# Self-attention scores: the two score matmuls of a head on different 32-row groups

## The chip, the cores and the metric

The kernel runs on one core of a Trainium2 chip. The metric is the device time of one execution in microseconds (us). TensorE (PE in the profile, PEld for its weight loads) multiplies matrices and writes PSUM; VectorE (DVE), ScalarE (ACT) and GpSimd (POOL) work on tiles of 128 partitions; SyncE (SP) issues nearly all DMAs of this kernel. Every engine runs its own instructions in program order and meets the others through semaphores.

## The reference

Four blocks follow one another on x of 2 x 1024 x 256: three cross-attentions on a context of 77 rows (the third with an MLP), and then a transformer block with quantised self-attention, quantised cross-attention and a gated MLP. The change touches the self-attention of the last block alone (16 heads of width 16, 1024 keys, no mask):

```
def _fq(x, delta, zp, n_bits):
    xi = _round_ste(x / delta) + zp
    xq = jnp.clip(xi, 0.0, 2.0 ** n_bits - 1.0)
    return (xq - zp) * delta

q = (x @ wq).reshape(b, n, H, DH).transpose(0, 2, 1, 3)
k = (ctx @ wk).reshape(b, m, H, DH).transpose(0, 2, 1, 3)
v = (ctx @ wv).reshape(b, m, H, DH).transpose(0, 2, 1, 3)
sim = jnp.einsum('bhid,bhjd->bhij', _fq(q, dq, 128.0, 8), _fq(k, dk, 128.0, 8)) * SCALE
attn = jax.nn.softmax(sim, axis=-1)
out = jnp.einsum('bhij,bhjd->bhid', _fq(attn, dw, 0.0, 8), _fq(v, dv, 128.0, 8))
...
h1 = _ln(x, ln1_g, ln1_b)
x = _attn(h1, h1, a1_wq, a1_wk, a1_wv, a1_wo, a1_bo, d_q1, d_k1, d_v1, d_w1) + x
```

## The kernel before

The 2048 rows of x are 16 tiles of 128 (T = 16, 8 of each batch) and 4 chunks of 512 (NCH = 4, CB = 2 of each batch). The stages run one after another: the three cross-attentions as one software pipeline, the MLP by chunks, the projections of the self-attention by chunks (`qkv_chunk`), the self-attention by heads, the cross-attention of the last block, the gated MLP by chunks.

**Projections.** For each chunk TensorE makes queries, keys and values in six PSUM banks (L748, L752), ScalarE reads each bank into a staging tile (L1007), and VectorE rounds and clips it (L1287) and writes the integers: queries as bf16 to `QT1` (L1293), keys twice to `KM[0]` and `KM[1]` (L1290, L1291), values to `V1`. `QT1` and `KM` hold one row of partitions for each of 128 of the 256 dimensions, and 2048 columns of queries or keys. In `KM[0]` the odd heads are zeroed and in `KM[1]` the even ones, so that one matmul may contract over the 32 partitions of two heads and get the score of one. On VectorE the first and the last chunk are written out, and the two between are the body of a hardware loop (`dve_chunks`). Each finished piece raises the semaphore `a_q`, 6 in a chunk: queries 2, keys 2, values 2.

**Self-attention.** There are 256 steps k, one for each tile t and head h. For each one:

- PE `sa_scores` (L770): two matmuls, one for each 512 keys of the batch (c = 0, 1), both from the same 32 partitions (`rows_of`, group j = h % 8 // 2), into the two banks of `SC[k % 3]`. It waits until the exponential of step k - 3 has read that buffer (`sa_exp`).
- DVE `sa_max` (L1303): the row maximum over 1024 scores. After it in VectorE's order stands the reciprocal of step k - 1 (L1309), which waits for that step's exponential.
- ACT `sa_exponentials`: scales the maximum (L1015), then the exponential over 1024 scores with its row sum (L1019).
- POOL `sa_round` (L463): probabilities times 255, rounded to a byte.
- SP: a DMA transpose of the bytes (L341), 4 buffers.
- PE `sa_values` (L780) of step k - 6, which waits for that transpose: 8 matmuls of 16 columns.

Once a tile, its heads being done, the output goes through a copy on ACT (L1025, at h = 6 of the next tile), two transposes on PE (L788, h = 9), a copy on ACT (L1029, h = 9), the output projection on PE (L794, h = 13, between that step's scores and values), the residual on DVE (L1314, h = 13) and its statistics (L1182, L1185, h = 14). L1314 stands in VectorE's order behind the reciprocal of its step, and ahead of the next step's maximum.

**DMA.** All DMAs of these stages are issued by SP in program order. After the third cross-attention's input SP waits for the end of the MLP (`m_yp`), issues the 2 MB load of the last MLP's weights `FW1` into `big` (L335), which the last stage alone reads, and then goes into the 256 transposes.

Of the kernel before, what the change touches and what calls it, by code (L numbers as in the profile page):

```python
# [26 lines left out]
BF16 = mybir.dt.bfloat16  # L27
# [4 lines left out]
P = 128  # L32
B, S, D, H, M = 2, 1024, 256, 16, 77
HD = D // H
DC = D // P
HH = H // DC
T = B * S // P
TB = S // P
CT = 4
R = CT * P  # L40
# [39 lines left out]
def program(nc, a, out, scratch):  # L80
    with ExitStack() as ctx:
# [100 lines left out]
        shift = sb("shift", [P, T])  # L182

        et_all = ET_space[:].rearrange("p g n -> p (g n)")
        EX = spare.rearrange("p (i n) -> p i n", i=SAB)

        E4 = [E[:, 0, :], E[:, 1, :], spare[:, 0:H * M], spare[:, H * M:2 * H * M]]
# [20 lines left out]
        def signal(name):  # L208
            if name not in names:
                names[name] = sem(name)  # L210
            return names[name]
# [66 lines left out]
        def _(sp):  # L278
# [47 lines left out]
            for c in range(NCH):  # L326
# [3 lines left out]
                if h == CB - 1:  # L330
                    sp.wait_ge(signal("at_out"), 16 * (c + 1))
                    sp.dma_start(A2[:, b * TB:(b + 1) * TB, :], srow[b]).then_inc(signal("a2_in"), 16)

            sp.wait_ge(signal("m_yp"), T)
            sp.dma_start(FW1, a["L3_xattn_ff_w1"].rearrange("(k p) n -> p k n", p=P)).then_inc(s_in["wbig"], 16)  # L335
            for k in range(T * H):
# [146 lines left out]
        def _(pe):  # L483
# [278 lines left out]
            def sa_scores(k):  # L762
                t, h = divmod(k, H)
                half, j, u = h // HH, h % HH // 2, h % 2
                rows_of = slice(j * 2 * HD, (j + 1) * 2 * HD)
                if k >= len(SC):
                    pe.wait_ge(signal("sa_exp"), k - len(SC) + 1)
                for c in range(2):
                    at = t // TB * S + c * 512
                    mm = pe.matmul(SC[k % len(SC)][:, c, :], QT1[rows_of, half, t * P:(t + 1) * P], KM[u][rows_of, half, at:at + 512],  # L770
                                   start=True, stop=True)
                mm.then_inc(signal("sa_sp"), 1)

# [280 lines left out]
        def _(dve):  # L1054
# [189 lines left out]
            def dve_chunks(emit):  # L1244
                emit(0)
                with dve.Fori(1, NCH - 1) as n:
                    emit(n)
                emit(NCH - 1)
# [21 lines left out]


            def qkv_chunk(n):
                if not isinstance(n, int):
                    dve.wait_ge(signal("m_x"), T)
                    dve.wait_ge(signal("rstd"), 8)
                if not (isinstance(n, int) and n == NCH - 1):
                    qkv_input(n + 1)
                for u in range(3 * DC):
                    i, h = u // DC, u % DC
                    dve.wait_ge(signal("a_rd"), n * 6 + u + 1)  # L1280
                    st = stage(u)
                    if i < 2:
                        dst, odd = [x[:, h, n * R:(n + 1) * R] if isinstance(n, int) else x[:, h, bass.ds(n * R, R)] for x in (KM if i else (QT1, QT1))]
                    else:
                        t = n * CT + 2 * h
                        dst = (V1[:, t:t + 2, :] if isinstance(t, int) else V1[:, bass.ds(t, 2), :]).rearrange("p t d -> p (t d)")
                    v.tensor_scalar(st, st, -ROUND, -128.0, ALU.add, ALU.max).then_inc(signal("a_cl"), 1)  # L1287
                    dve.wait_ge(signal("a_cl"), n * 6 + u + 1)
                    if i == 1:
                        v.tensor_scalar(dst, st, 127.0, parity[:, 0:1], ALU.min, ALU.mult)  # L1290
                        v.tensor_scalar(odd, st, 127.0, parity[:, 1:2], ALU.min, ALU.mult).then_inc(signal("a_q"), 1)  # L1291
                    else:
                        v.tensor_scalar(dst, st, 127.0, None, ALU.min).then_inc(signal("a_q"), 1)  # L1293

            dve_chunks(qkv_chunk)

            dve.wait_ge(signal("a_q"), 6 * NCH)
            def sa_max(k):
# [69 lines left out]
```

## Time and profile before

| | us |
|---|---|
| time, median of 3 runs | 1247.24 (1246.63 to 1248.14) |
| profiled execution | 1245.92 |
| its span | 1244.2 |
| DVE busy | 791.1 (64%) |
| ACT busy | 734.0 (59%) |
| PE busy | 1061.8 (85%) |
| POOL busy | 572.2 (46%) |

The span is the time from the first to the last instruction that the profiler recorded; 1.7 us of the execution lie around it. Shares are over the whole span, in which the stages have different limits, so the stage of the self-attention is read by itself below. Its 256 steps are alike but for the tile's end, and the timeline of one tile shows all of it.

### The profile page before, as it was taken

The page shows a single profiled execution, that of the slowest core. Times are in us where ns is not written, and L with a number is a line of the kernel's source. Part 1 is how long each engine was busy: PE and PEld are TensorE (multiplying, and loading weights), DVE is VectorE, ACT ScalarE, POOL GpSimd, SP SyncE. Part 2 cuts the span into 40 slices and gives each one's busy share as a digit, 9 for nine tenths or more (in the row PEclk, how much of TensorE's full clock was granted, in tenths as well). Part 3 has the DMA queues.
Part 4 walks back from the last instruction along what each step waited for, and adds up shares of the span by engine and source line. Part 5 has one row for each costly group of instructions (what it writes and reads, how often), then busy time and mean ns, then how long its engine had stood idle before and what let it go on. Part 6 is the DMA issues. An engine that isn't in the chain of part 4 may idle for free.

```text
span 1244.2 us, 21487 instructions
## 1 busy us (share of the span) xinstructions
PE 1061.8 (85%) x8007; PEld 615.0 (49%) x8007; DVE 791.1 (64%) x1168; ACT 734.0 (59%) x1432; POOL 572.2 (46%) x509
## 2 busy tenths in 40 slices
PE   4898966899899998788888898888984766899998
PEld 3676745677666665232333333333332544465565
DVE  2887885888612135788888888888872999412211
ACT  3665645666522224799999989999982564311110
POOL 3445543775300010477777777777774764100000
PEclk8998988999999999755555555555556786899999
DMA  5520001110000010498999898999890000000000
GB/s 169 142 67 7 6 5 48 40 52 2 2 1 1 0 68 0 77 170 153 158 165 158 162 158 156 159 163 162 159 159 17 1 1 1 1 17 1 17 17 17
DMA packets 298976, 88.89 MB, mean 71 GB/s; under 512 B 283067, under 2 KB 297341, under 8 KB 298621
## 3 DMA queue, kind: packets, MB, share of 16 engines
q1 hardware_dynamic: 298877, 87.58, 36.8%
q8 instruction: 61, 1.00, 0.3%
q14 instruction: 38, 0.31, 0.1%
HBM read 15.68 MB, written 4.19 MB: 16 GB/s over the span
## 4 chain that ended last, share of the span: by engine, by line
PE 47%; ACT 24%; DVE 14%; issue 8%; POOL 3%; DMA 2%; SPq 2%; DVEq 0%; POOLq 0%; ACTq 0%
ACT hT L1019 16%; PE MP L699 9%; PE SP L821 9%; PE SP L720 4%; PE MP L588 4%; PE MP L644 4%; ACT nms L1015 3%; DVE nmx L1303 3%; DVE sm L1161 3%; DVE mx L1145 3%; PE SP L748 2%; PE TP L624 2%; PE MP L794 2%; PE SP L770 2%; PE MP L658 2%
## 5 line engine op out<-in xcount | busy, mean ns | idle before, releaser
L463 POOL TENSOR_SCALAR E<-hT,rrec,inv 128x1024 uint8<-128x1024 f32 x256 | 306.2, 1196 | 156.4 <-DVE rrec L1309 149.3
L1303 DVE TENSOR_REDUCE nmx<-SP 128x1 f32<-128x1024 f32 x171 | 208.7, 1222 | 8.6 <-PE SP L770 7.2
L1019 ACT ACTIVATE hT<-SP,nms,sim_scale 128x1024 f32<-128x1024 f32 x171 | 205.8, 1203 | 5.6
L780 PEld LDWEIGHTS MP<-V,A 128*128 128x128 f16 x2048 | 78.9, 106 | 204.5 <-DMA A<-E 102.8
L1145 DVE TENSOR_REDUCE mx<-SP 128x16 f32<-128x1232 f32 x64 | 91.5, 1430 | 75.4 <-PE SP L605 47.4
L388 POOL TENSOR_TENSOR E<-E,rec 128x1232 f32<-128x1232 f32 x32 | 72.0, 2248 | 87.6 <-DVE rec L1166 69.9
L821 PE MATMUL SP<-XT,big 128*128 128x512 f32 x256 | 110.6, 593 | 1.5 <-ACT XT L890 1.5
L780 PE MATMUL MP<-V,A 128*128 128x16 f16 x2048 | 97.9, 177 | 12.7 <-DMA A<-E 12.5
L388 POOL TENSOR_TENSOR hT<-hT,rec 128x1232 f32<-128x1232 f32 x32 | 71.9, 2248 | 79.9 <-DVE rec L1166 62.9
L1303 DVE TENSOR_REDUCE nmx<-TP 128x1 f32<-128x1024 f32 x85 | 103.8, 1221 | 3.7 <-PE TP L770 3.7
L1019 ACT ACTIVATE hT<-TP,nms,sim_scale 128x1024 f32<-128x1024 f32 x85 | 102.3, 1203 | 2.8
L770 PE MATMUL SP<-A,kq 32*128 32x512 bf16 x172 | 88.1, 613 | 16.1 <-ACT hT L1019 14.9
L770 PE MATMUL SP<-kq 32*128 32x512 bf16 x170 | 87.1, 613 | 16.2 <-ACT hT L1019 14.0
L1045 ACT ACTIVATE QT<-SP,cols 128x512 f32<-128x512 f32 x32 | 22.0, 687 | 121.0 <-PE SP L821 121.0
L1015 ACT ACTIVATE nms<-nmx,sim_scale 128x1 f32<-128x1 f32 x256 | 72.9, 285 | 24.7 <-DVE nmx L1303 24.7
L644 PE MATMUL MP<-ET,kq 128*32 128x128 f32 x1632 | 62.6, 281 | 25.4 <-ACT ET L925 15.3
L1309 DVE RECIPROCAL rrec<-rsum 128x1 f32<-128x1 f32 x256 | 41.6, 162 | 63.6 <-ACT hT L1019 63.5
L821 PEld LDWEIGHTS SP<-XT,big 128*128 128x128 f32 x256 | 48.6, 190 | 61.2 <-issue 55.9
L925 ACT ACTIVATE ET<-TP 128x512 f32<-128x512 f32 x144 | 70.3, 527 | 13.6 <-PE TP L624 11.4
L1334 DVE SCALAR_TENSOR_TENSOR hT<-SP,cols,QT 128x512 f32<-128x512 f32 x32 | 24.0, 750 | 80.5 <-PE SP L821 80.2
L644 PEld LDWEIGHTS MP<-ET,kq 128*32 128x32 f32 x1632 | 50.0, 112 | 36.0 <-issue 25.6
L379 POOL TENSOR_SCALAR ms<-mv 128x8 f32<-128x8 f32 (+1 forms) x5 | 1.0, 204 | 141.3 <-DVE mv L1185 71.6
(204 smaller groups left out, 1942.7 us busy)
## 6 DMA issues: line engine op xcount, KB each, us to landing
A<-E SPq DMA_TRANSPOSE x256, 3.3
X<-in_x SPq DMA_DIRECT2D x4, 512.0 KB, 7.9
big<-in_L_xattn_W SPq DMA_DIRECT2D x2, 1024.0 KB, 9.6
scratch<-AT SPq DMA_DIRECT2D x4, 512.0 KB, 2.9
A<-scratch SPq DMA_DIRECT2D x2, 1024.0 KB, 5.3
big<-in_L_xattn_ff_w SPq DMA_DIRECT2D x1, 2048.0 KB, 9.4
out<-X SPq DMA_DIRECT2D x4, 512.0 KB, 2.9
w_L_xattn_ff_w<-in_L_xattn_ff_w SPq DMA_DIRECT2D x1, 1024.0 KB, 10.3
```

The lines of the kernel that those rows point to most:

```text
L388: g.tensor_tensor(e, e, rec[:, t % 2, :].unsqueeze(2).broadcast_to((P, H, M)), ALU.mult).then_inc(L.s("rn"), 1)
L463: g.tensor_scalar(RN_low[:, i, :], EX[:, i, :], rrec[:, i:i + 1], inv[:, 3:4], ALU.mult, ALU.mult).then_inc(signal("sa_rn"), 1)
L644: mm = pe.matmul(MP[j * TS:(j + 1) * TS, 0, h * P:(h + 1) * P], L.vb[0:w, b, PARTS.index((c, p)), :], (ET16 if L.quant else ET)[0:w, c * P ...
L699: mm = pe.matmul(MP[:, j % 2, 0:D], hT[:, k, j * P:(j + 1) * P], w[:, k, :], start=k == 0, stop=k == F2 // P - 1)
L770: mm = pe.matmul(SC[k % len(SC)][:, c, :], QT1[rows_of, half, t * P:(t + 1) * P], KM[u][rows_of, half, at:at + 512], start=True, stop=True)
L780: mm = pe.matmul(MP[:, t % 2, h * HD:(h + 1) * HD], PF[:, k % SAB, c, :], V1[:, t // TB * TB + c, h * HD:(h + 1) * HD], start=c == 0, stop ...
L821: mm = pe.matmul(SP[:, 2 * (f % 2) + half, :], FW1[:, k, half * F2 + f * P:half * F2 + (f + 1) * P], XT[:, k, :], start=k == 0, stop=k == ...
L925: s.activation(ET[:, g * 4 * P:g * 4 * P + w], TP[:, g % 2, 0:w], ACT.Copy).then_inc(L.s("et"), 1)
L1015: s.activation(nms[:, i:i + 1], nmx[:, i:i + 1], ACT.Copy, scale=sim_scale[:, 0:1]).then_inc(signal("sa_nms"), 1)
L1019: s.activation(EX[:, i, :], SC[k % len(SC)].rearrange("p a n -> p (a n)"), ACT.Exp, bias=nms[:, i:i + 1], scale=sim_scale[:, 0:1], accum_o ...
L1145: v.tensor_reduce(m.rearrange("p (j v) -> p j v", j=NJ), src, AX, ALU.max).then_inc(L.s("mx"), 1)
L1303: v.tensor_reduce(nmx[:, i:i + 1], SC[k % len(SC)].rearrange("p a n -> p (a n)"), AX, ALU.max, negate=True).then_inc(signal("sa_max"), 1)
```

## The change

The two matmuls of a step now take different 32-row groups. For the first 512 keys nothing changes (group j). For the later 512 keys of each batch the keys stand in `KM` with the two halves of 64 partitions exchanged, so that group j's dimensions lie in group (j + 2) % 4, and the matmul takes its queries from `QR`, a copy of `QT1` with the halves exchanged.

The exchange is done by DMA (`swap_halves`: two DMAs, each moves 64 partitions). For each chunk SP waits for its queries and keys (`a_q`) and exchanges the queries into `QR` (in the space of `ET`, unused between the two cross-attention stages). In the second chunk of each batch VectorE writes the keys to `KS` (in the space of two weights that are no longer used), and SP exchanges them into `KM`: 2 DMAs in chunks 0 and 2, 6 in chunks 1 and 3, 16 in all. The semaphores `sa_swap0` and `sa_swap1` count them for each batch; PE waits for them before the first scores of each batch, and VectorE's last chunk waits for `sa_swap0` before it writes `KS` again. VectorE's loop over chunks is now written out in full.

```
+        QR = et_all.bitcast(BF16).rearrange("p (k n) -> p k n", k=DC)
+        KS = [W[n][:].rearrange("p k n -> p (k n)").bitcast(BF16).rearrange("p (k n) -> p k n", k=DC) for n in ("L0_xattn_Wq", "L0_xattn_Wo")]
...
+            def swap_halves(dst, src, done):
+
+                for lo, hi in ((0, P // 2), (P // 2, 0)):
+                    sp.dma_start(dst[lo:lo + P // 2], src[hi:hi + P // 2]).then_inc(signal(done), 16)
+
+            for n in range(NCH):
+                sp.wait_ge(signal("a_q"), 6 * n + 2 * DC)
+                cols_of = slice(n * R, (n + 1) * R)
+                swap_halves(QR[:, :, cols_of], QT1[:, :, cols_of], f"sa_swap{n // CB}")
+                if n % CB == CB - 1:
+                    for u in range(2):
+                        swap_halves(KM[u][:, :, cols_of], KS[u], f"sa_swap{n // CB}")
             sp.wait_ge(signal("m_yp"), T)
             sp.dma_start(FW1, a["L3_xattn_ff_w1"].rearrange("(k p) n -> p k n", p=P)).then_inc(s_in["wbig"], 16)
...
             def sa_scores(k):
                 t, h = divmod(k, H)
                 half, j, u = h // HH, h % HH // 2, h % 2
-                rows_of = slice(j * 2 * HD, (j + 1) * 2 * HD)
+                if k % (TB * H) == 0:
+                    pe.wait_ge(signal(f"sa_swap{t // TB}"), 16 * 2 * (CB + 2))
                 if k >= len(SC):
                     pe.wait_ge(signal("sa_exp"), k - len(SC) + 1)
-                for c in range(2):
-                    at = t // TB * S + c * 512
-                    mm = pe.matmul(SC[k % len(SC)][:, c, :], QT1[rows_of, half, t * P:(t + 1) * P], KM[u][rows_of, half, at:at + 512],
+                for c, q in enumerate((QT1, QR)):
+                    at, group = t // TB * S + c * 512, (j + 2 * c) % NJ
+                    rows_of = slice(group * 2 * HD, (group + 1) * 2 * HD)
+                    mm = pe.matmul(SC[k % len(SC)][:, c, :], q[rows_of, half, t * P:(t + 1) * P], KM[u][rows_of, half, at:at + 512],
                                    start=True, stop=True)
...
             def qkv_chunk(n):
-                if not isinstance(n, int):
+                if n == 1:
                     dve.wait_ge(signal("m_x"), T)
                     dve.wait_ge(signal("rstd"), 8)
...
-                    if i < 2:
-                        dst, odd = [x[:, h, n * R:(n + 1) * R] if isinstance(n, int) else x[:, h, bass.ds(n * R, R)] for x in (KM if i else (QT1, QT1))]
+                    if i == 0:
+                        dst = QT1[:, h, n * R:(n + 1) * R]
+                    elif i == 1 and n % CB == CB - 1:
+                        if n >= CB:
+                            dve.wait_ge(signal("sa_swap0"), 16 * 2 * (CB + 2))
+                        dst, odd = [x[:, h, :] for x in KS]
+                    elif i == 1:
+                        dst, odd = [x[:, h, n * R:(n + 1) * R] for x in KM]
...
-            dve_chunks(qkv_chunk)
+            for n in range(NCH):
+                qkv_chunk(n)
```

On SP, between the last cross-attention of the first pipeline and the output, the queue before reads as follows (`big` is the space of `FW1`, `A<-E` the transposes):

```order
L329 DMA scratch<-AT 128x2x512 x2
L332 DMA A<-scratch 128x8x256
L335 DMA big<-in_L_xattn_ff_w 128x2x2048
L341 DMA_TRANSPOSE A<-E 128x8x128 x256
L345 DMA out<-X 128x4x256 x4
```

And after (`ET<-kq` are the queries' exchanges, `kq<-w_...Wq` and `A<-w_...Wo` those of the keys from `KS`; chunks 0 and 1 stand in the first three rows of them, 2 and 3 in the other three):

```order
L331 DMA scratch<-AT 128x2x512 x2
L334 DMA A<-scratch 128x8x256
L339 DMA ET<-kq 64x2x512 x4
L339 DMA kq<-w_L_xattn_Wq 64x2x512 x2
L339 DMA A<-w_L_xattn_Wo 64x2x512 x2
L339 DMA ET<-kq 64x2x512 x4
L339 DMA kq<-w_L_xattn_Wq 64x2x512 x2
L339 DMA A<-w_L_xattn_Wo 64x2x512 x2
L349 DMA big<-in_L_xattn_ff_w 128x2x2048
L355 DMA_TRANSPOSE A<-E 128x8x128 x256
L359 DMA out<-X 128x4x256 x4
```

The load of `FW1` now stands behind all sixteen exchanges, and so behind the keys of the last chunk, right ahead of the first transpose.

On PE, the first scores of the self-attention before (three steps whose buffers are free, then the first that wait for an exponential):

```order
L770 MATMUL SP<-kq 128x512 [waits a_q,a_rd]
L770 MATMUL SP<-kq 128x512
L770 MATMUL SP<-A2,kq 128x512 x2
L770 MATMUL TP<-kq 128x512 x2
L770 MATMUL SP<-A2,kq 128x512 [waits sa_exp]
L770 MATMUL SP<-A2,kq 128x512
```

And after (`ET` is the space of `QR`):

```order
L786 MATMUL SP<-kq 128x512 [waits sa_swap0,a_q,a_rd]
L786 MATMUL SP<-kq,ET 128x512
L786 MATMUL SP<-A2,kq 128x512
L786 MATMUL SP<-A2,ET 128x512
L786 MATMUL TP<-kq 128x512
L786 MATMUL TP<-kq,ET 128x512
L786 MATMUL SP<-A2,kq 128x512 [waits sa_exp]
L786 MATMUL SP<-A2,ET 128x512
```

The count and the order of the matmuls are the same; each second one has other operands, and the first waits for one semaphore more (so does the first of the second batch, for `sa_swap1`).

## Rows read from the trace of the kernel before

**Rows 1.** Two windows: us; PE, PEld, DVE, ACT, POOL busy; PEclk, DMA share, GB/s.
```profile
455.80:507.40 51.60, 44.93 (x152) 26.80 (x152) 30.22 (x70) 22.99 (x30) 3.93 (x3) 1.00 0.12 41
507.40:937.00 429.60, 371.94 (x2642) 132.54 (x2642) 346.39 (x557) 393.01 (x799) 316.93 (x272) 0.50 0.91 158
```

**Rows 2.** Waits from 520 to 940 us: us in total, times, longest us.
```profile
ACT nms L1015 <- DVE nmx L1303: 21.7, 32, 1.5
...
DVE nmx L1303 <- PE SP L770: 7.2, 11, 0.7
...
DVE nmx L1303 <- PE TP L770: 3.7, 5, 0.7
```

**Rows 3.** Timeline of one tile's end: start us, us, engine, line, what, [idle before].
```profile
711.75 1.03 PE L770 MATMUL TP<-A,kq 32*128 32x512 bf16 x2 [0.17 <-ACT hT L1019]
...
712.71 2.08 PE L794 MATMUL MP<-w_L_xattn_a_wo,OT 128*128 128x256 f32 x4
...
713.32 1.22 DVE L1303 TENSOR_REDUCE nmx<-TP 128x1 f32<-128x1024 f32 x1
713.43 1.20 ACT L1019 ACTIVATE hT<-SP,nms,sim_scale 128x1024 f32<-128x1024 f32 x1
...
714.83 0.42 DVE L1314 TENSOR_TENSOR X<-MP,X 128x256 f32<-128x256 f32 x1
...
714.92 1.03 PE L770 MATMUL SP<-kq 32*128 32x512 bf16 x2
714.94 1.20 ACT L1019 ACTIVATE hT<-TP,nms,sim_scale 128x1024 f32<-128x1024 f32 x1
...
715.99 1.22 DVE L1303 TENSOR_REDUCE nmx<-SP 128x1 f32<-128x1024 f32 x1 [0.73 <-PE SP L770]
...
717.24 0.29 ACT L1015 ACTIVATE nms<-nmx,sim_scale 128x1 f32<-128x1 f32 x1 [1.01 <-DVE nmx L1303]
...
717.57 1.20 ACT L1019 ACTIVATE hT<-SP,nms,sim_scale 128x1024 f32<-128x1024 f32 x1
...
719.23 0.29 ACT L1015 ACTIVATE nms<-nmx,sim_scale 128x1 f32<-128x1 f32 x1 [0.36 <-DVE nmx L1303]
...
719.56 1.20 ACT L1019 ACTIVATE hT<-SP,nms,sim_scale 128x1024 f32<-128x1024 f32 x1
```

**Rows 4.** Timeline, the first scores: matmuls of steps 0 (SP) and 2 (TP).
```profile
507.48 0.37 PE L770 MATMUL SP<-kq 32*128 32x512 bf16 x1 [1.88 <-DVE V L1293]
507.50 0.39 PE L770 MATMUL TP<-kq 32*128 32x512 bf16 x1
507.70 0.37 PE L770 MATMUL SP<-kq 32*128 32x512 bf16 x1
```

**Rows 5.** DMA issues of the page: KB each, us from issue to landing.
```profile
A<-E SPq DMA_TRANSPOSE x256, 3.3
...
big<-in_L_xattn_ff_w SPq DMA_DIRECT2D x1, 2048.0 KB, 9.4
```

**Rows 6.** SP's issue time of two lines, from their lists: ns min/median/max.
```profile
L308 SPq DMA_DIRECT2D kq<-VS x75: 637/811/1463, 18.2 to 159.7; - x75
...
L329 SPq DMA_DIRECT2D scratch<-AT x4: 359/362/511, 189.9 to 255.7; - x4
```

**Rows 7.** Timeline, from the last keys to the first values of the self-attention.
```profile
503.86 0.48 DVE L1291 TENSOR_SCALAR A<-AT,parity 128x512 bf16<-128x512 f32 x1
...
513.97 5.65 SPq L341 DMA_TRANSPOSE A<-E  x4
...
517.89 0.38 PE L780 MATMUL MP<-V,A 128*128 128x16 f16 x8
...
518.44 1.03 PE L770 MATMUL SP<-A,kq 32*128 32x512 bf16 x2 [0.17 <-ACT hT L1019]
```

**Rows 8.** Lists of lines 1303 and 1019: duration ns min/median/max, first and last start.
```profile
L1303 DVE TENSOR_REDUCE nmx<-SP x171: 1203/1222/1225, 508.2 to 929.8; 128x1 f32<-128x1024 f32 x171
...
L1019 ACT ACTIVATE hT<-SP,nms,sim_scale x171: 1203/1203/1205, 511.0 to 931.4; 128x1024 f32<-128x1024 f32 x171
```

More of the change, by code:

```diff
@@ L1272, in qkv_chunk @@
             def qkv_chunk(n):
-                if not isinstance(n, int):
+                if n == 1:
                     dve.wait_ge(signal("m_x"), T)
                     dve.wait_ge(signal("rstd"), 8)
-                if not (isinstance(n, int) and n == NCH - 1):
+                if n < NCH - 1:
                     qkv_input(n + 1)
@@ L1281, in qkv_chunk @@
                     st = stage(u)
-                    if i < 2:
-                        dst, odd = [x[:, h, n * R:(n + 1) * R] if isinstance(n, int) else x[:, h, bass.ds(n * R, R)] for x in (KM if i else (QT1, QT1))]
+                    if i == 0:
[6 more added lines that the diff above has]
+                        dst, odd = [x[:, h, n * R:(n + 1) * R] for x in KM]
                     else:
                         t = n * CT + 2 * h
-                        dst = (V1[:, t:t + 2, :] if isinstance(t, int) else V1[:, bass.ds(t, 2), :]).rearrange("p t d -> p (t d)")
+                        dst = V1[:, t:t + 2, :].rearrange("p t d -> p (t d)")
                     v.tensor_scalar(st, st, -ROUND, -128.0, ALU.add, ALU.max).then_inc(signal("a_cl"), 1)
```

## The prediction

> **What bounds the kernel now.** I first read the windows view by stage: the self-attention holds 429.6 of the 1244.2 us, and ScalarE is busy in 393.0 of them, more than any other engine; TensorE runs at its lower clock level there (granted 0.50, so 1.2 of 2.4 GHz) [rows 1]. Then the timeline of one tile, to see what the other 36 us are. In the even part of a tile one exponential starts 1.51 us after the other (713.43 and 714.94) [rows 3]: 1.20 for itself and 0.31 for the scaled maximum ahead of it, with no wait. There ScalarE is the bound, and scores that come sooner are worth nothing. At a tile's end two steps are longer: from 714.94 to 717.57, 2.63 us, and on to 719.56, 1.99 [rows 3]. That is 1.12 and 0.48 us of lost ScalarE time. The list of waits says who is late: ScalarE waits 21.7 us for the maximum, in 32 waits, two a tile; and VectorE waits 10.9 us for scores (7.2 + 3.7) in 16 waits, one a tile [rows 2].
>
> The first long step, followed back: the maximum of that step starts at 715.99 after 0.73 us idle, since its scores (714.92, 1.03 long) end only at 715.95. They are late because PE was in the output projection (712.71 to 714.79), which itself had to follow the scores of the step before (711.75 to 712.78) [rows 3]. So two pairs of scores with one projection between them lie in a row on the path. The second long step is VectorE's own: ScalarE waits 0.36 for a maximum (at 719.23) ahead of which the tile's statistics stand in VectorE's order, with no wait for PE [rows 3].
>
> **The pair of matmuls.** Before, a pair takes 1.03 us: one matmul, and 0.43 later the other. That is how two on one row group behave. How two on different groups behave the trace shows by chance at the first scores: steps 0 and 2 belong to different groups, and the first matmul of step 2 starts at 507.50, 0.02 after that of step 0, while the second one of step 0, on its own group, waits until 507.70; the two side by side take 0.37 and 0.39, no longer than alone [rows 4]. That is 512 columns into different banks, as in the changed pair, though at the full clock. At the lower clock I take the same: a pair of 1.03 - 0.43 + 0.02 = 0.62 us, 0.41 less. From both sides: 0 less if the overlap fails, 0.43 if it is perfect; that a pair becomes longer than two in a row rows 4 exclude.
>
> The Trainium skill (TensorE: Matmul & The Clock Gate, section Part 3, packing small matmuls) gives 3.07 times for four 512-column matmuls on four row groups rather than 4. If a pair paid as much as that, 4 / 3.07 = 1.30 lengths of a matmul, it would be an estimated 0.8 us, and the sum below some 4 us poorer; no row here shows such a loss, and rows 4 show nearly none.
>
> **What a tile gains.** The two pairs on the path bring the late scores 2 x 0.41 = 0.82 us forward, to an end at 715.13. VectorE can't use all of it: its residual (L1314) runs from 714.83 to 715.25 [rows 3]. So the maximum starts at 715.25 in place of 715.99, and its wait of 0.73 goes; what is late next is the residual, which leaves about 0.4 of the 1.12. The second loss of 0.48 stays, since the statistics stay. This holds in each of the 15 tiles whose residual falls among later scores, and the sum of the waits is in the list: 10.9 us in 16 [rows 2]. I take it whole: **-10.9**. From the other side: if a pair saves less than about 0.37, the gain is twice that saving in each tile, down to nothing.
>
> **What the start gains.** The first maximum waits for both matmuls of step 0, the second of which starts 0.20 after it could [rows 4]: **-0.2**.
>
> **The exchanges.** 16 DMAs on SP's queue. Those of chunks 0 to 2 run in the projections, where the DMA engines are busy 0.12 of the time [rows 1], and the waits for `sa_swap0` (PE at the start, VectorE in chunk 3) are for exchanges of chunks 0 and 1: the youngest is two chunks old, 2 x 12.9 us (51.6 / 4), less a landing of a few us. What follows the wait on VectorE is the rest of chunk 3 and on PE all of the self-attention, so that cover must hold. `sa_swap1` is asked for at step 128, some 200 us after its transfers. VectorE writes as many pieces of the same shape as before, only elsewhere. Its written-out loop takes no time from the path, PE being busy 44.9 of the 51.6 us of that stage [rows 1]. Cost 0; bounds -0.5 to +0.5 for the loop.
>
> **The load moved.** The 2 MB of `FW1` went out at the end of the MLP; now it stands behind the last exchange, and the transposes behind it. The last keys are done at 503.86 + 0.48 = 504.34 [rows 7]. SP then issues 6 exchanges. The trace has no DMA of 64 x 2 x 512 bf16; the nearest rows are an issue of 0.36 us (L329) and one of 0.81 (L308, of scattered 64-byte pieces) [rows 6]. So `FW1` is issued between 506.5 and 509.2, and 9.4 later [rows 5] lands between 515.9 and 518.6. The first transpose goes out at 513.97 and lands 3.3 later, 517.3 [rows 5, 7]. At the lower end it is not touched. At the upper end, were it to begin only behind `FW1`, it would land at 518.6 + 3.3 = 521.9. Its reader is the values matmul at 517.89 (0.38 long), behind which the scores of step 7 are queued (518.44) [rows 7]. VectorE asks for a step's scores 1.57 us after they start (711.75, maximum at 713.32) [rows 3], here at 520.0; with 0.62 for a pair and 0.38 for the values, a landing until about 519.0 costs nothing. Hence 0 to 2.9 us, once. I take 0, since the exchanges move rows of 1 KB and are nearer to L329. A loss below nothing is excluded: nobody waited for `FW1`.
>
> **Sum.** -10.9 - 0.2 = -11.1 from the profiled execution's 1245.92 (span 1244.2 and 1.7 around it) gives 1234.8. The median of the runs is 1.3 above that execution, and the difference is carried over: 1247.2 - 11.1 = **1236.1 us**, 0.9% faster.
>
> **Rivals.**
> - *The gain is there in part.* The overlap is worse at the lower clock, or the moved load delays the first transposes. A pair 0.25 shorter instead of 0.41 gives 15 x 0.50 = 7.5; 2.9 for the load leaves 8.2 of 11.1. The one gives 1239.5, the other 1239.0, both 1242.4. For it: DMA is busy 0.91 of the self-attention [rows 1], and no row shows an overlapped pair at this clock. Against it: rows 4.
> - *No change, 1247.* ScalarE is the bound, or the two matmuls don't overlap after all. For it: ScalarE's 393 of 429.6 us [rows 1]. Against it: the 0.73 idle ahead of one maximum a tile, named as PE's, and ScalarE's 1.01 right behind it [rows 3]. The Trainium skill says that row tiling speeds up TensorE but not what reads PSUM (TensorEngine Tiling (Array Packing), section Performance Considerations, PSUM Bottleneck); by that rule alone the whole gain is lost, and the trace agrees for 13 or 14 steps of 16, not for the tile's end.
> - *Slower.* Two matmuls now write two PSUM banks at once while VectorE and ScalarE read others. If that stretches the readers, it does so in all 256 steps. The maximum takes 1203 to 1225 ns and may already show 22 ns for one writer; the exponential, the bound, takes 1203 to 1205 whatever PE does [rows 8]. Another 22 ns on the exponential would cost 256 x 0.022 = 5.6 us; from 11.1 / 256 = 43 ns a step on it outweighs the gain. At 60 ns the time is 1247.2 - 11.1 + 15.4 = 1251.5. Against it: the exponential's spread of 2 ns.
> - *Faster still.* TensorE returns to its upper level in the self-attention. Then the projection halves too, but the maximum is held by the residual and gains nothing more; only the last tile's projection, 2.1 us with nobody beside it, and its transposes gain, about 1.4: 1234.7. Against it: the clock stayed at 0.50 with PE busy 372 of 429.6 us [rows 1], and now PE is busy less.
>
> **How the numbers follow.** Forecast 0.72, with its own range 1234.5 to 1239; in part 0.12; no change 0.08; slower 0.04; faster still 0.04. The range is 1233.5 to 1242: below, the upper clock and a loop of 0.5; above, most of the partial case. A difference of 0.2% (2.5 us) is what a measurement of this kernel can tell from none. Faster by more than that: 0.72 + 0.12 + 0.04 = 0.88; within it 0.08; slower 0.04.
>
> **What would show it.** A pair of scores in the timeline of 0.6 to 0.65 us and not 1.03, its second matmul 0.02 behind the first; VectorE's waits for scores gone from some 11 us to under 1; ScalarE's waits for the maximum from 21.7 to about 11, still two a tile; the step after the residual at 1.9 in place of 2.63, the one after the statistics at 1.99 still; the even steps at 1.51; the self-attention stage near 418 us; `FW1` landing before 517. The prediction is wrong if pairs stay at 1.03, if the maximum after the residual still waits for PE, if the even steps are longer than 1.51, or if the first values stand past 519 for a transpose.

## The result and the profile after

The changed kernel takes 1233.04 us (median of 4 runs, 1231.45 to 1233.69), the kernel before on the same chip 1246.93 (1245.86 to 1248.14): a ratio of 0.9886 [0.9869, 0.9904], 13.9 us faster. The forecast of 1236.1 had the direction and the mechanism; the gain is a quarter larger than the 11.1 that I worked out, and the time lies half a microsecond below the range. The profiled execution took 1233.69 us, its span is 1232.0.

In the changed kernel's numbering the scores are L786, the maximum L1326, the reciprocal L1332, the residual L1337, the scaled maximum L1031, the exponential L1035, the values L796, the projection L810, the statistics L1198 and L1201.

The windows view again first, cut at the same events as [rows 1] (columns as there):

```profile
457.20:508.80 51.60, 44.93 (x152) 26.80 (x152) 30.08 (x71) 23.00 (x30) 3.93 (x3) 1.00 0.14 33
508.80:925.10 416.30, 270.80 (x2642) 126.71 (x2642) 344.88 (x557) 392.97 (x799) 318.05 (x272) 0.50 0.97 169
```

The self-attention went from 429.6 to 416.3 us. TensorE does the same 2642 matmuls in 270.8 us busy rather than 371.9, at the same lower clock level (0.50); ScalarE's 393.0 are unchanged, so it is simply busy for a larger share of the stage. The projections before it take the same 51.6 us, but begin 1.4 us later, after stages which the change doesn't touch; so the profiled executions differ by 12.2 us where the stage gained 13.3. Such a shift need be no effect of the change: over the twelve kernels of this document the first exponential of the self-attention stands anywhere from 510.8 to 512.5 us (511.0 before, 512.5 in e6, which differs from it only behind that point).

The timeline of the same tile's end (columns as in [rows 3]):

```profile
707.32 0.16 DVE L1332 RECIPROCAL rrec<-rsum 128x1 f32<-128x1 f32 x1 [0.21 <-ACT hT L1035]
707.34 0.60 PE L786 MATMUL TP<-A,kq 32*128 32x512 bf16 x1 [0.59 <-ACT hT L1035]
707.35 0.60 PE L786 MATMUL TP<-A,ET 32*128 32x512 bf16 x1
707.40 1.23 DVE L1326 TENSOR_REDUCE nmx<-SP 128x1 f32<-128x1024 f32 x1
...
707.88 2.07 PE L810 MATMUL MP<-w_L_xattn_a_wo,OT 128*128 128x256 f32 x4
...
710.08 0.60 PE L786 MATMUL SP<-kq 32*128 32x512 bf16 x1
710.09 0.60 PE L786 MATMUL SP<-kq,ET 32*128 32x512 bf16 x1
...
710.35 0.16 DVE L1332 RECIPROCAL rrec<-rsum 128x1 f32<-128x1 f32 x1 [0.21 <-ACT hT L1035]
710.43 0.42 DVE L1337 TENSOR_TENSOR X<-MP,X 128x256 f32<-128x256 f32 x1
710.53 1.20 ACT L1035 ACTIVATE hT<-TP,nms,sim_scale 128x1024 f32<-128x1024 f32 x1
...
710.77 1.22 DVE L1326 TENSOR_REDUCE nmx<-SP 128x1 f32<-128x1024 f32 x1
...
712.01 0.29 ACT L1031 ACTIVATE nms<-nmx,sim_scale 128x1 f32<-128x1 f32 x1 [0.19 <-DVE nmx L1326]
712.14 0.43 DVE L1198 BATCH_NORM_STATS2 bst<-X 128x6 f32<-128x256 f32 x1
...
712.34 1.20 ACT L1035 ACTIVATE hT<-SP,nms,sim_scale 128x1024 f32<-128x1024 f32 x1
...
714.00 0.29 ACT L1031 ACTIVATE nms<-nmx,sim_scale 128x1 f32<-128x1 f32 x1 [0.36 <-DVE nmx L1326]
...
714.33 1.21 ACT L1035 ACTIVATE hT<-SP,nms,sim_scale 128x1024 f32<-128x1024 f32 x1
```

The two matmuls of a pair start together and end together after 0.60 us; before, a pair took 1.03. The step after the residual, 710.53 to 712.34, is 1.81 us (2.63 before), the one after the statistics, to 714.33, is 1.99 as before. VectorE's maximum (710.77) no longer waits for scores, which had ended at 710.69. It starts 0.34 after the residual starts, while the residual's row still runs to 710.85.

Of the waits from 520 to 930 us, those on the chain ScalarE, VectorE, PE come down to one line (us in total, times, longest); the two lines of VectorE waiting for scores [rows 2] are gone:

```profile
ACT nms L1031 <- DVE nmx L1326: 8.3, 30, 0.4
```

Two waits in each of 15 tiles are left, 0.19 and 0.36 us in the tile above, both for VectorE.

The start, to be read against [rows 4] (the pairs of steps 0 and 2, and the first maximum):

```profile
508.90 0.37 PE L786 MATMUL SP<-kq 32*128 32x512 bf16 x1 [1.84 <-issue]
...
508.90 0.38 PE L786 MATMUL SP<-kq,ET 32*128 32x512 bf16 x1
...
508.91 0.38 PE L786 MATMUL TP<-kq 32*128 32x512 bf16 x1
...
508.92 0.39 PE L786 MATMUL TP<-kq,ET 32*128 32x512 bf16 x1
...
509.40 1.23 DVE L1326 TENSOR_REDUCE nmx<-SP 128x1 f32<-128x1024 f32 x1 [0.60 <-PE TP L786]
```

Four matmuls on four row groups run side by side here, at the upper clock level (granted 1.00), none longer than 0.39 us.

And the DMAs that the change adds or moves: from the page's list of issues (KB, us to landing), then SP's issue time of one exchange line (ns min/median/max) and of the load:

```profile
big<-in_L_xattn_ff_w SPq DMA_DIRECT2D x1, 2048.0 KB, 8.8
```

```profile
L339 SPq DMA_DIRECT2D ET<-kq x8: 590/608/732, 466.7 to 506.5; - x8
```

```profile
L349 SPq DMA_DIRECT2D big<-in_L_xattn_ff_w x1: 597/597/597, 509.7 to 509.7; - x1
```

An exchange holds SP for 0.61 us, between the two rows by which I bounded it [rows 6]. The load goes out at 509.7 and lands 8.8 later, at 518.5, which is past my 517 even without the 1.4 us of the later start (517.1). It does delay the first transposition: that one, issued at 515.2, lands 4.2 us later (by the list of its line), where the kernel before has 3.3 and e4, with the load ahead, 3.4. The first values wait for it:

```profile
519.48 0.38 PE L796 MATMUL MP<-V,A 128*128 128x16 f16 x8 [0.72 <-DMA A<-E]
```

Less the 1.4 us of the later start this is 518.1, still under the 519 up to which I had reckoned it free, and no step between two exponentials is longer for it.

### The profile page after: what moved, and what is told of

It is laid out like the page before. It is cut to its first block, busy times and chain, and to the rows that moved or that the text cites. A ratio compares the mean times of both kernels' runs of the same rounds, so it can differ in the third digit from the quotient of the medians.

```text
span 1232.0 us, 21452 instructions
## 1 busy us (share of the span) xinstructions
PE 962.7 (78%) x8007; PEld 610.3 (50%) x8007; DVE 789.8 (64%) x1168; ACT 734.3 (60%) x1432; POOL 574.2 (47%) x509
## 4 chain that ended last, share of the span: by engine, by line
PE 45%; ACT 25%; DVE 14%; issue 8%; POOL 4%; DMA 2%; SPq 2%; DVEq 0%; POOLq 0%; ACTq 0%
ACT hT L1035 17%; PE MP L713 9%; PE SP L837 9%; PE SP L734 4%; PE MP L602 4%; PE MP L658 4%; ACT nms L1031 4%; DVE nmx L1326 3%; DVE sm L1177 3%; DVE mx L1161 3%; PE SP L762 2%; PE TP L638 2%; PE MP L672 2%; PE SP L619 2%; PE MP L810 2%
## 5 line engine op out<-in xcount | busy, mean ns | idle before, releaser
L1035 ACT ACTIVATE hT<-SP,nms,sim_scale 128x1024 f32<-128x1024 f32 x171 | 205.9, 1204 | 5.7
L1326 DVE TENSOR_REDUCE nmx<-SP 128x1 f32<-128x1024 f32 x171 | 208.8, 1222 | 0.7 <-PE TP L786 0.6
L796 PEld LDWEIGHTS MP<-V,A 128*128 128x128 f16 x2048 | 79.1, 107 | 135.0 <-DMA A<-E 97.7
L796 PE MATMUL MP<-V,A 128*128 128x16 f16 x2048 | 98.3, 177 | 27.7 <-DMA A<-E 26.6
L1035 ACT ACTIVATE hT<-TP,nms,sim_scale 128x1024 f32<-128x1024 f32 x85 | 102.4, 1204 | 2.9
L1326 DVE TENSOR_REDUCE nmx<-TP 128x1 f32<-128x1024 f32 x85 | 103.8, 1221 | 0.0
L786 PE MATMUL SP<-A,kq 32*128 32x512 bf16 x86 | 51.6, 600 | 45.0 <-ACT hT L1035 45.0
L1332 DVE RECIPROCAL rrec<-rsum 128x1 f32<-128x1 f32 x256 | 41.6, 163 | 63.8 <-ACT hT L1035 63.8
L1031 ACT ACTIVATE nms<-nmx,sim_scale 128x1 f32<-128x1 f32 x256 | 73.0, 285 | 11.1 <-DVE nmx L1326 11.1
L786 PE MATMUL SP<-kq 32*128 32x512 bf16 x85 | 51.0, 600 | 35.6 <-ACT hT L1035 32.7
L941 ACT ACTIVATE ET<-TP 128x512 f32<-128x512 f32 x144 | 70.4, 528 | 13.5 <-PE TP L638 11.3
```

The source lines that it names most:

```text
L786: mm = pe.matmul(SC[k % len(SC)][:, c, :], q[rows_of, half, t * P:(t + 1) * P], KM[u][rows_of, half, at:at + 512], start=True, stop=True)
L796: mm = pe.matmul(MP[:, t % 2, h * HD:(h + 1) * HD], PF[:, k % SAB, c, :], V1[:, t // TB * TB + c, h * HD:(h + 1) * HD], start=c == 0, stop ...
L941: s.activation(ET[:, g * 4 * P:g * 4 * P + w], TP[:, g % 2, 0:w], ACT.Copy).then_inc(L.s("et"), 1)
L1031: s.activation(nms[:, i:i + 1], nmx[:, i:i + 1], ACT.Copy, scale=sim_scale[:, 0:1]).then_inc(signal("sa_nms"), 1)
L1035: s.activation(EX[:, i, :], SC[k % len(SC)].rearrange("p a n -> p (a n)"), ACT.Exp, bias=nms[:, i:i + 1], scale=sim_scale[:, 0:1], accum_o ...
L1326: v.tensor_reduce(nmx[:, i:i + 1], SC[k % len(SC)].rearrange("p a n -> p (a n)"), AX, ALU.max, negate=True).then_inc(signal("sa_max"), 1)
```

## The experiments

For all kernels one sum is read from the timeline: the time from the first exponential of the self-attention to the last, 255 steps. At 1.512 us a step it would be 385.6; what is over falls to particular steps of a tile. "Copies" are the steps after h = 5 and 8, in which ScalarE itself has a copy more, "residual" and "statistics" the steps behind these two on VectorE, and what remains are steps that a late transpose or PE made longer.

| kernel | first to last exponential | copies | residual | statistics | rest | time, median (range) | ratio to before |
|---|---|---|---|---|---|---|---|
| before | 420.3 | 9.5 | 17.2 | 7.5 | 0.5 | 1246.93 (1245.86 to 1248.14) | |
| after | 407.0 | 9.6 | 4.5 | 7.2 | 0.2 | 1233.04 (1231.45 to 1233.69) | 0.9886 [0.9869, 0.9904] |
| e1, one group | 420.4 | 9.5 | 17.6 | 7.4 | 0.4 | 1246.65 (1245.04 to 1249.68) | 0.9994 [0.9983, 1.0005] |
| e2, two pairs a tile | 407.2 | 9.5 | 4.5 | 7.4 | 0.2 | 1232.81 (1232.31 to 1235.10) | 0.9888 [0.9866, 0.9910] |
| e3, all but these two | 419.1 | 9.5 | 16.9 | 7.4 | -0.1 | 1245.17 (1243.31 to 1249.58) | 0.9981 [0.9967, 0.9994] |
| e4, load first | 407.0 | 9.6 | 4.5 | 7.2 | 0.2 | 1232.68 (1231.63 to 1233.61) | 0.9881 [0.9859, 0.9902] |
| e5, maximum ahead | 408.5 | 9.6 | 5.2 | 6.6 | 1.6 | 1236.11 (1234.27 to 1239.84) | 0.9920 [0.9903, 0.9936] |
| e6, before, maximum ahead | 427.5 | 10.0 | 18.9 | 6.7 | 6.4 | 1255.56 (1254.64 to 1256.16) | 1.0067 [1.0054, 1.0080] |
| e7, e5 with split projection | 402.9 | 9.6 | 0.4 | 4.8 | 2.5 | 1228.90 (1227.90 to 1234.75) | 0.9865 [0.9845, 0.9885] |
| e8, split projection alone | 406.8 | 9.5 | 4.6 | 7.2 | 0.0 | 1233.60 (1233.28 to 1235.26) | 0.9895 [0.9880, 0.9910] |
| e9, statistics under copies | 401.0 | 11.1 | 4.5 | 0.0 | -0.2 | 1228.67 (1227.20 to 1230.83) | 0.9860 [0.9840, 0.9879] |
| e10, end cleared | 397.7 | 11.1 | 0.2 | 0.1 | 0.8 | 1224.97 (1224.45 to 1226.01) | 0.9830 [0.9816, 0.9844] |

(In e5 to e7 the statistics act one step later; their row counts that step. In e9 and e10 the step after h = 6 is counted with the copies. The ratio is to runs of the kernel before on the same chip as the kernel's own.)

**e1, everything but the other groups.** The exchanges, the moved load and the written-out loop stay; both matmuls use the first group again.

```
-                for c, q in enumerate((QT1, QR)):
-                    at, group = t // TB * S + c * 512, (j + 2 * c) % NJ
+                for c, q in enumerate((QT1, QT1)):
+                    at, group = t // TB * S + c * 512, j
```

> All of the change stands (exchanges, moved load, written-out loop), but both matmuls of a pair take one row group again; the scores of the later keys are then computed from the wrong dimensions, and the work is the same. Theory A (the whole gain comes from pairs side by side, and counts only around the output projection): the time of the kernel before, 1246.9, at most 1 us more for the moved load; step after the residual 2.63 us again, VectorE's waits for scores about 11 us again. Rival B (2 to 3 us of the gain come from the exchanges, the moved load or the loop): 1244 to 1245.

Measured 1246.65, a ratio of 0.9994. The waits from 520 to 930 us are those of before [rows 2]:

```profile
ACT nms L1031 <- DVE nmx L1326: 20.6, 29, 1.5
DVE nmx L1326 <- PE SP L786: 7.7, 11, 0.7
DVE nmx L1326 <- PE TP L786: 3.7, 5, 0.7
```

So the whole gain comes from the row groups, and all that was added around them costs less than this measurement can tell.

**e2, two pairs a tile.** Different groups only in steps 13 and 14 of the tiles after the first, 30 of 256 pairs.

```
+                pair = t > 0 and h in (LAG + 8, LAG + 9)
+                for c, q in enumerate((QT1, QR if pair else QT1)):
+                    at, group = t // TB * S + c * 512, (j + 2 * c * pair) % NJ
```

> Pairs on different row groups only in the heads 13 and 14 of the tiles 1 to 15, the one ahead of the output projection and the one behind it: 30 of 256 pairs; in the others the later keys' scores are taken from the wrong dimensions. Theory A: 15 x 0.82 = 12.3 us of the gain, so about 1234.6, down to 1233.2 if the uneven long steps (1.4 us in all in the profile of before) go with them. Rival C (the gain is spread over all pairs): 30/256 of 13.9 us, 1245.3.

Measured 1232.81: the whole gain. The same stretch of waits has, of these three lines, only this one:

```profile
ACT nms L1032 <- DVE nmx L1327: 8.6, 30, 0.6
```

**e3, the other 226 pairs.** The same edit with `pair = not (...)`.

> The complement: pairs on different row groups everywhere but in the heads 13 and 14 of the tiles 1 to 15, where the later keys' scores are taken from the wrong dimensions. Theory A: 0.2 us at the start and at most 1.4 us of uneven steps, so 1245.3 to 1246.7, the step after the residual at 2.63. Rival C: 226/256 of 13.9 us, 1234.7.

Measured 1245.17. VectorE waits for scores as before; the steps after the residual are 2.63 again. Between e1 and e3 the stage loses 1.24 us (420.38 to 419.14), all of it in steps that had been uneven. One of these in the kernel before, where a late transpose holds the values and the scores behind them:

```profile
579.05 0.39 PE L780 MATMUL MP<-V,A 128*128 128x16 f16 x8 [0.69 <-DMA A<-E]
579.37 1.03 PE L770 MATMUL SP<-A,kq 32*128 32x512 bf16 x2
...
580.33 2.07 PE L794 MATMUL MP<-w_L_xattn_a_wo,OT 128*128 128x256 f32 x4
...
582.02 1.20 ACT L1019 ACTIVATE hT<-SP,nms,sim_scale 128x1024 f32<-128x1024 f32 x1
...
584.86 0.29 ACT L1015 ACTIVATE nms<-nmx,sim_scale 128x1 f32<-128x1 f32 x1 [1.54 <-DVE nmx L1303]
...
585.18 1.20 ACT L1019 ACTIVATE hT<-SP,nms,sim_scale 128x1024 f32<-128x1024 f32 x1
```

That step took 3.17 us and not 2.63 (582.02 to 585.18, with rounding), since PE came late to the projection. That with shorter pairs PE has caught up by then is my reading of e3's steps, which are even; no run takes this cause by itself.

**e4, the load first.** The 2 MB load goes out ahead of the exchanges again, as it did before.

```
+            sp.wait_ge(signal("m_yp"), T)
+            sp.dma_start(FW1, a["L3_xattn_ff_w1"].rearrange("(k p) n -> p k n", p=P)).then_inc(s_in["wbig"], 16)
...
             for n in range(NCH):
...
-            sp.wait_ge(signal("m_yp"), T)
-            sp.dma_start(FW1, a["L3_xattn_ff_w1"].rearrange("(k p) n -> p k n", p=P)).then_inc(s_in["wbig"], 16)
```

> The changed kernel with the 2 MB load issued ahead of the exchanges, as before the change; the computation is complete. The profile of the changed kernel shows the first transpose landing 4.2 us after its issue in place of 3.3, with the load landing 3.3 us after that issue. Theory A (the shorter pairs cover that delay): 1233.0, within 0.3, and the first transpose at 3.3. Rival D (the moved load costs up to its 0.9 us or more): 1232.1 or less.

Measured 1232.68, which can't be told from the changed kernel (1231.63 to 1233.61 against 1231.45 to 1233.69), and the same 407.0 from the first exponential to the last. The first transposition lands 3.4 us after its issue, not 4.2: the delay was the load's, and no exponential came later by it, in e1 with its pairs of 1.03 us neither.

Then the tile's end: what holds the 0.30 and 0.48 us that are left in each tile, and in particular what held the maximum behind the residual, of which I had misjudged the start.

**e5 and e6, the maximum one step ahead.** In VectorE's order the maximum of step k + 1 stands ahead of the reciprocal of step k - 1; e5 is the changed kernel, e6 the one before.

```
+            sa_max(0)
             for k in range(T * H + H):
-                if k < T * H:
-                    sa_max(k)
+                if k + 1 < T * H:
+                    sa_max(k + 1)
                 if 1 <= k <= T * H:
                     sa_reciprocal(k - 1)
```

> The changed kernel, with VectorE's maximum of step k + 1 issued ahead of the reciprocal of step k - 1, and so ahead of the residual and the statistics too. The step after the statistics (1.99) should fall to 1.51, 15 x 0.48 = 7.2 us. About the step after the residual (1.81) the two readings differ. A, the one of my prediction: the residual, ahead of the maximum in VectorE's order, holds it, so this step falls to 1.51 as well, another 15 x 0.30 = 4.5 us, and the time is 1233.0 - 11.7 = 1221.3 us. B: the scores of that step, behind the projection on PE, end at 710.69 and hold the maximum (710.77) by themselves, so the step stays between 1.7 and 1.8, and the time is 1224.5 to 1226. C: the reciprocals now stand behind a maximum of 1.22 us, the rounding and the transposes come later, and PE's values wait for them ahead of the scores: the gain is lost, 1233 or more.

> The kernel before, with the same edit of VectorE's order. The step after the statistics should fall from 1.99 to 1.51 (7.2 us). If the two pairs and the projection in a row on PE set the step after the residual, as I take it, that step stays at about 2.6 with VectorE waiting for scores, and the time is 1247.2 - 7.2 = 1240 us. If VectorE's order alone was the cause, both go and it comes to about 1247.2 - 24 = 1223 us, and the overlap of the two matmuls would have been one of two ways to the same gain.

Measured 1236.11 and 1255.56: both slower than without the edit, by 3.1 and 8.4 us (of e5's 3.1, 1.5 lie between the first exponential and the last; the rest I can't place, and its runs scatter by 5.6). A and B fell; C is what the trace shows. In e5, in the tile's middle:

```profile
706.13 0.39 PE L796 MATMUL MP<-V,A 128*128 128x16 f16 x8 [0.69 <-DMA A<-E]
...
706.63 0.60 PE L786 MATMUL SP<-kq 32*128 32x512 bf16 x1
...
707.27 1.22 DVE L1326 TENSOR_REDUCE nmx<-SP 128x1 f32<-128x1024 f32 x1 [0.49 <-PE SP L786]
...
708.41 0.15 DVE L1332 RECIPROCAL rrec<-rsum 128x1 f32<-128x1 f32 x1
...
708.67 1.20 POOL L477 TENSOR_SCALAR E<-hT,rrec,inv 128x1024 uint8<-128x1024 f32 x1 [0.58 <-DVE rrec L1332]
```

The reciprocal stands behind a maximum that waits for scores; the rounding on POOL waits for the reciprocal (0.58), the values for a transposition that was issued later (0.69 on PE; at the median it goes out 3.6 us after the step's exponential starts, against 2.8 in the changed kernel), and the scores stand behind the values. So VectorE's wait for scores is back, 66.8 us in all between 515 and 915 us (45.2 and 21.6, by its list of waits). The maximum at 707.27 starts 0.04 after the end of its pair (706.63 and 0.60); before the change it was the same 0.04 (715.95 and 715.99 in [rows 3]). So the 0.60 of a pair, whose end the profile only models, is confirmed by the engine that waits for it. The edit put a ring of waits in place of the one it was to remove. And the residual and the statistics still stand ahead of the following maximum, so that the tile's end is hardly shorter. My expectation for e6, 1240, failed too. The step after the residual stayed at 2.63, as expected, but the 0.48 us of the statistics didn't go: they moved one step on, which took 1.99. And 6.4 us came up in other steps, against 1.6 in e5; that PE has less to spare with pairs of 1.03 us would explain it.

**e7 and e8, the projection in two halves.** Its two accumulating steps stand behind the scores of steps 12 and 13 (the function itself, not shown, takes the half as an argument); e7 has e5's order, e8 that of the changed kernel.

```
...
-                if k >= H and k % H == LAG + 8:
-                    sa_out_projection(k // H - 1)
+                if k >= H and k % H in (LAG + 7, LAG + 8):
+                    sa_out_projection(k // H - 1, k % H - LAG - 7)
```

> As the first kernel of this group, and the output projection in two halves: its two accumulating steps stand behind the scores of steps 12 and 13 rather than both behind those of step 13. With both VectorE's order and PE's projection out of the way the steps after the residual and the statistics should be 1.51 each, 15 x (0.30 + 0.48) = 11.7 us under the changed kernel: 1221.3 us. What is left over 1.51 are the two copies on ScalarE's own order (1.88 and 1.78 in a tile). If something else holds them (transposes, reciprocals), it stays at 1225 or above.

> The changed kernel with the projection in two halves alone, VectorE's order as it is. A: the residual holds the maximum behind it, so the step stays at 1.81 and the time at 1233 us. B: the scores behind the projection hold it, so the step falls below 1.75 and the time to 1232 or less. The step after the statistics stays at 1.99 in both.

e8, 1233.60, is A to the letter. Its tile's end:

```profile
709.01 0.60 PE L786 MATMUL SP<-kq,ET 32*128 32x512 bf16 x1
...
709.81 0.42 DVE L1338 TENSOR_TENSOR X<-MP,X 128x256 f32<-128x256 f32 x1
...
710.15 1.21 DVE L1327 TENSOR_REDUCE nmx<-SP 128x1 f32<-128x1024 f32 x1
```

The scores are done at 709.61, half a microsecond before they are wanted, and the maximum still starts 0.34 after the residual. So in the changed kernel it is the residual, not PE, that sets this start, and it does so 0.08 before the residual's row ends. e7 came to 1228.90, not to 1221.3, so its other branch holds (something else, 1225 or above): the step after the residual is down to 1.51 in most tiles, the one in which the statistics act is not (1.81).

**e9, the statistics under ScalarE's copies.** bn_stats of a tile moves to step 6 of the tile after next and bn_aggr to step 9, where ScalarE has its own copies.

```
-                if k >= H and k % H == LAG + 9:
-                    statistics(k // H - 1, k % 2, 1)
+                if k >= 2 * H and k % H == LAG + 1:
+                    v.drain()
+                    v.bn_stats(bst[:, 0, :], row(X, k // H - 2))
+                if k >= 2 * H and k % H == LAG + 4:
+                    v.drain()
+                    v.bn_aggr(row(mv[1], k // H - 2), bst[:, 0, :]).then_inc(signal("mv1"), 1)
+            statistics(T - 1, 0, 1)
```

> The changed kernel with the statistics taken out of the tile's end: bn_stats of a tile stands at step 6 of the tile after next and bn_aggr at step 9, beside the two copies on ScalarE that lengthen the steps there (1.88 and 1.78), so that VectorE has 0.37 and 0.27 us to spare. A: the chain that holds the tile's end is VectorE's own order (exponential, reciprocal, next maximum, with hardly any slack), so what is added to it costs nothing where ScalarE does something else: the step after the statistics falls from 1.99 to 1.51, the copies' steps stay at 1.88 and 1.78, the step after the residual stays at 1.81, and 14 x 0.48 = 6.7 us go: 1226.3 us. B: the cover is not there, the copies' steps grow by what VectorE takes, 0.43 and 0.18, and the time stays near 1232.

A: the step after the statistics is 1.51, and the stage is 5.9 us shorter than after (7.2 gained and 0.3 in the rest, 1.6 given back in the step after h = 6, which is now 1.62 and which neither reading named). The median is 1228.67, 4.4 under the changed kernel (3.2 by the two ratios) and not 6.7. In the profiled executions 2.7 us more lie behind the last exponential and 1.4 less ahead of the first. Neither can be put down to the edit: the stretch behind the last exponential is 315.5 us here, but 315.3 in e1 and 311.2 in e2, which have the same instructions there as the changed kernel (312.7), and the one ahead varies as said above.

**e10, the end cleared.** e9 with the split projection, and at step 13 alone the maximum of step 14 ahead of the reciprocal and the residual (the lines of this last edit).

```
...
-                if k < T * H:
+                if k < T * H and not (k >= H and k % H == LAG + 9):
                     sa_max(k)
+                if H <= k < T * H and k % H == LAG + 8:
+                    sa_max(k + 1)
```

> The kernel before this one of the group, with the residual's cost taken away as well: at step 13 alone VectorE takes the maximum of step 14 ahead of the reciprocal of step 12 and the residual, and the projection is in two halves (steps 12 and 13), so that the scores of step 14 are there by then. A: only ScalarE's own copies are left over 1.51, in all 9.6 us of the stage; 15 x 0.30 = 4.5 us more go: 1221.8 us. B: the reciprocal of step 12, some 0.5 us later, makes a transposition late and PE's values hold later scores, as when every maximum was moved: 1226 us or more.

Measured 1224.97, a ratio of 0.9830 [0.9816, 0.9844]. The time lies between A's 1221.8 and B's 1226; the steps are A's but for the 1.6 us of e9 and 0.8 in the rest, and 1.1 more lie behind the stage. It is the fastest kernel here, 21 us under before (1246.33 in its group of runs) and 7 to 8 under after (by the ratios and by the medians). This tile's end has no wait of ScalarE for a maximum left:

```profile
705.81 1.22 DVE L1327 TENSOR_REDUCE nmx<-SP 128x1 f32<-128x1024 f32 x1
...
706.07 1.20 ACT L1036 ACTIVATE hT<-TP,nms,sim_scale 128x1024 f32<-128x1024 f32 x1
...
707.02 0.40 DVE L1338 TENSOR_TENSOR X<-MP,X 128x256 f32<-128x256 f32 x1
707.27 0.28 ACT L1032 ACTIVATE nms<-nmx,sim_scale 128x1 f32<-128x1 f32 x1
...
707.58 1.20 ACT L1036 ACTIVATE hT<-SP,nms,sim_scale 128x1024 f32<-128x1024 f32 x1
```

The maximum of step 14 is taken at 705.81, before the exponential of step 13 has begun, and the residual at 707.02 stands beside that exponential: one step of 1.51 where the changed kernel has 1.81 and the one before 2.63.

## Why the prediction was right, and where it was wrong

**Where the gain is: right.** Not the pairs at large, but the two of them with a projection between in each tile's end. e2 against e3 shows it: 30 pairs bring the whole gain, the other 226 alone 1.2 us.

**The pair: right.** 0.62 us was forecast from the accident in [rows 4], 0.60 came, and at the lower clock too: two on two groups take no longer than one, and four at the start no longer than 0.39 us each. One reading in that sum was off without an effect on it: on one group the second matmul starts 0.40 us after the first and its row is 0.63 long (medians of the kernel before), where I wrote that the other follows 0.43 later; the pair's 1.03 is the same. The Trainium skill gives 3.07 times for four row groups (TensorE: Matmul & The Clock Gate, section Part 3), and the estimated 0.8 us that I drew from it for a pair did not come. The fault was in the estimate, which counted four matmuls on one group as four full lengths: in this trace each further one costs 0.43 and not 0.60 (1.03 for two), so four in a row on one group would take an estimated 0.60 + 3 x 0.43 = 1.89 us, and 1.89 / 3.07 = 0.62, one matmul's time. If the figure counts against four in a row, the trace agrees with it. The Trainium skill's rule that row tiling doesn't speed up what reads PSUM (TensorEngine Tiling (Array Packing), section Performance Considerations) holds for the even steps, which stayed at 1.51; alone it would have left the 13.9 us out.

**What a tile gains: wrong, and this is the step that failed.** "So the maximum starts at 715.25 in place of 715.99, and its wait of 0.73 goes": 10.9 us in 16 waits. Measured: the maximum starts 0.34 us after the residual's start, not 0.42, and so in that tile it would stand at 715.17. The step falls from 2.63 to 1.81, 0.82 a tile, and 15 x 0.82 = 12.3 us. e8 shows that the residual sets this even with the scores long there. I read the end of a row as the time at which the next instruction on VectorE can start. The trace of before had what speaks against it, beside the rows I showed (reciprocal and maximum, reciprocal and residual):

```profile
713.24 0.16 DVE L1309 RECIPROCAL rrec<-rsum 128x1 f32<-128x1 f32 x1 [0.21 <-ACT hT L1019]
713.32 1.22 DVE L1303 TENSOR_REDUCE nmx<-TP 128x1 f32<-128x1024 f32 x1
714.75 0.16 DVE L1309 RECIPROCAL rrec<-rsum 128x1 f32<-128x1 f32 x1 [0.21 <-ACT hT L1019]
714.83 0.42 DVE L1314 TENSOR_TENSOR X<-MP,X 128x256 f32<-128x256 f32 x1
```

The reciprocal ends at 713.40 and 714.91, and what follows it starts 0.08 earlier. Taking the residual as 0.34 long gives 12.3, and 1234.7. The term of the sum that was mis-sized is thus the -10.9: 12.3 by the tile's end, and 1.2 more by what follows.

**What I left out: the uneven steps.** Some tiles' steps were longer than 2.63 or 1.51, because a transposition landed late and PE had no time to make it up. They were about 1.2 us of the stage before (e1 against e3), they are nearly nothing after. With both terms the stage's gain is 12.3 + 1.2 = 13.5, against 13.3 measured (420.3 - 407.0), and the time 1247.2 - 0.2 - 13.5 = 1233.5; the half microsecond to 1233.04 is less than the runs differ among themselves.

**The range.** It ended 2.6 us under the forecast, for a higher clock and the loop only. The chief term was bounded from the side of no gain and not from the other: I gave no lower end to the residual's start and none to waits that hide in other steps.

**The rest: right.** The start gained 0.2. The exchanges and the moved load cost nothing that shows (e1, e4), though the load landed later than 517. The even steps kept 1.51: the readers of PSUM are not stretched, and the rival that wanted 22 to 60 ns more on each exponential falls:

```profile
L1326 DVE TENSOR_REDUCE nmx<-SP x171: 1203/1223/1226, 509.4 to 917.6; 128x1 f32<-128x1024 f32 x171
```

```profile
L1035 ACT ACTIVATE hT<-SP,nms,sim_scale x171: 1204/1204/1206, 512.3 to 919.2; 128x1024 f32<-128x1024 f32 x171
```

That is 1 ns more than [rows 8] in either, a quarter of a microsecond over 256 steps, and e8, with the same pairs, has a median of 1203 on the exponential again. The clock stayed at its lower level, so that rival falls as well. The residue of ScalarE's waits came to 8.3 us instead of about 11, by the same 0.08 a tile and the uneven steps.

## What to carry to other kernels

When a wait is taken away, work out the new start from what stands ahead in the waiting engine's own order, and take its effective length from the trace, start to next start, rather than from the end of its row. Look for the few instructions of a period that lie on the path: here 30 of 256 pairs were worth everything, and the next gain lay in moving two small VectorE instructions to steps in which ScalarE is busy with something else (e9, e10). An engine that has just time enough can't be relieved by looking ahead everywhere, since what is pushed back (here the reciprocals) feeds a ring that comes round as a later wait (e5, e6).

## What the hardware showed unexpectedly

- Two 32-row matmuls of 512 columns on different row groups start within 0.01 us of each other and take 0.60 us each at the lower clock level: the second one is free. On the same group a pair takes 1.03.
- VectorE starts an instruction that has nothing to wait for some 0.08 us before the row of the one ahead ends: reciprocal and maximum, and reciprocal and residual, in every kernel here, residual and maximum wherever the scores are there. Between the two instructions of the statistics, where the kernel drains the engine, the second starts 0.07 after the end of the first (712.14 + 0.43 and 712.64).
- The transposes land in 3.1 to 5.2 us after (median 3.4), and in 3.0 to 5.5 before (median 3.3), as the list of that line gives it; the late ones lengthened steps before (e1 against e3: 1.2 us in all) and hardly any after.
- TensorE was at its upper level (granted 1.00) for the first scores, fell to its lower one (0.50) some 4 us into the stage, and stayed there to the stage's end, both with 372 of 430 us busy and with 271 of 416.
